# A transformer block on one core: the second attention tile turned and stored in halves, its low part taken ahead of a maximum, and finished rows added ahead of a turning

## The chip, the cores and the metric

The program runs on one core of a Trainium2 chip, as one launch. A core has an engine for matrix products (PE; its weight loads are shown apart as PEld), a vector engine (DVE), a scalar engine (ACT), a general engine (POOL) and an engine that mostly issues DMA transfers (SP). Each engine takes its own instructions strictly in order; engines wait for each other through semaphores. ACT also issues transfers (shown as ACTq), in its place between its other instructions. The metric is the device time of the program in microseconds (us). The kernel before took 229.39 us, the median of three runs (228.8 to 229.43).

## The reference

`x` is 2 x 1024 x 256, and everything is float32. With D = 256 and a hidden width of 1024:

```
h   = film(rmsnorm(x), cond)                  # scale and shift from the condition
Q, K, V = h @ q_w + q_b, h @ k_w + k_b, h @ v_w + v_b
attn = softmax(Q K^T / 16)                    # over 1024 keys
x   = x + (attn @ V) @ proj_w + proj_b
h   = film(rmsnorm(x), cond)
out = x + gelu(h @ mlp_w1 + mlp_b1) @ mlp_w2 + mlp_b2
```

## The kernel before, in words

Rows of `x` are handled in 16 tiles of 128 queries (t = 0 to 15, eight for each batch), and in 4 groups of 4 tiles (g = 0 to 3). Every matrix operand is kept as two parts, a high one (HI, rounded to PE's format) and a low one (LO, what is left over), and a product is three passes: LO x HI, HI x LO, HI x HI. So each operand that is made on the way costs one instruction for the high part (mostly on ACT or POOL) and a subtraction on DVE for the low part.

**Attention.** For a tile t, PE computes the scores against 1024 keys into two banks (`scores`, L785). DVE takes the row maximum (`row_maximum`, L652 and L655), ACT the exponentials (`exp`, L425). The probabilities have to be turned before PE can use them: DVE turns blocks of 32 x 32 (`turn_blocks`, L669 to L672) into `turned[t % 2]` (`turned` for even tiles, a part of `raw` for odd ones), ACT issues a store of that to DRAM (`store_turned`, L443 to L448), SP loads it back with the blocks at their new places (four transfers, L237, into `keys_first[t % 2]`), ACT rounds it to the high part (`crossed_hi`, L436), DVE subtracts for the low part (`crossed_lo`, L677), and PE multiplies with V (`attention`, L859). The scores of tile t and the attention of tile t - 4 alternate on PE (LAG = 4).

What sets the order is the code of each engine, written out by hand. On ACT the loop over t has, for t = 4: `crossed_hi(1)`, `exp(4)`; and at the end of t = 3: `exp(3)`, `store_turned(3)`. On DVE the loop has for t = 3: `turn_blocks(2)`, `crossed_lo(0)`, `row_maximum(3)`, `turn_blocks(3)`; for t = 4: `row_maximum(4)`, `crossed_lo(1)`, `add_attention(0)`, a piece of the second film's sums (L530), `turn_blocks(4)`; and so on for each later t. PE waits with the scores of tile t for the exponentials of tile t - 2, since these two share banks.

Tile 0 is special: it is turned in two halves (L669, L670), stored in two halves (L443, L445, each with a semaphore of its own), and SP loads its first two quarters when the first half is out.

**MLP.** For a group g PE runs over 8 hidden tiles m: `hidden(g, m)` (L785), ACT applies gelu twice (L501: in full and rounded), DVE subtracts (`gelu_low`, L731), and PE multiplies with the second weight two steps later (`project_hidden`, L906 to L914) into four banks, one for each tile of the group. When group g - 1 has its last product, DVE adds the four banks to `x_rows` (`finished_rows`, two instructions a tile, L750 and L752), and only then may PE's `project_hidden(g, 0)` write these banks anew (it waits for `rows_done`, tile by tile). The normed rows of the next group are turned by DVE (`turn_rows`, L559), stored by SP (L244), loaded back (L248), scaled by ACT (`columns_after`, L470, after the gelu of m = 5), rounded by POOL (L291) and split by DVE (`low_columns`, L573). At the border of two groups DVE's order is `gelu_low(g, 0)`, `turn_rows(g + 1)`, `finished_rows(g - 1)`, `gelu_low(g, 1)`. That happens for g = 1 and g = 2; for g = 3 there is nothing left to turn.

Of the kernel before, what the change touches and what calls it, by code (L numbers as in the profile page):

```python
# [47 lines left out]
def film_block_kernel(nc, x, vectors, rows, qk_weights, vp_weights, k_w, film1_wT, film2_wT, out_bias,  # L48
                      mlp_w1, mlp_w2, out):
    B, N, D = x.shape  # L50
# [19 lines left out]
    with ctx:  # L70
# [3 lines left out]
        def sem(name):  # L74
            return ctx.enter_context(nc.semaphore(name))
# [76 lines left out]
        turned_out = [sem("turned_out_even"), sem("turned_out_odd")]  # L152
        keys_in = [sem("keys_in_even"), sem("keys_in_odd")]
        stored = sem("stored")
        first_half_turned, first_half_out = sem("first_half_turned"), sem("first_half_out")
        half_added = sem("half_added")
        rows_turned, rows_out, columns_in = sem("rows_turned"), sem("rows_out"), sem("columns_in")

# [33 lines left out]
        @block.sync  # L192
        def _(sp):
            def load(dst, src, done):
                sp.dma_start(dst, src).then_inc(done, 16)  # L195

            def load_x(g):
                b, t = divmod(g * GT, KT)
                load(x_rows[:, g * GT:(g + 1) * GT, :], x_v[:, b, t:t + GT, :], x_in[g])

            load(x_rows[:, 0:GT // 2, :], x_v[:, 0, 0:GT // 2, :], x_half_in)
            load(x_rows[:, GT // 2:GT, :], x_v[:, 0, GT // 2:GT, :], x_in[0])
            for e in range(DT):
                load(qk_raw[:, e, :], qk_weights[:, e, :], wqk_in[e])
            load(vcol[:, :], vectors, vec_in)
            load(cond_rows[0], rows[0:B, :].partition_broadcast(P), wide_in)
            load(film_wT[0], film1_wT, film_in[0])
            load(raw[:, QK_END:VP_END], vp_weights, wvp_in)
            load_x(1)
            load(wk, k_w, k_in)  # L210
            load(bias_rows[:, :, :], rows[B:B + 2, :].partition_broadcast(P), k_in)
            load(add_row[:, :, :], out_bias.partition_broadcast(P), rows_in)
            load_x(2)
            load_x(3)
            load(film_wT[1], film2_wT, film_in[1])

            sp.wait_ge(addrow_done, 1)
            load(w1_raw.rearrange("p (t n) -> p t n", t=DT), mlp_w1, w1_in)
            sp.wait_ge(coef_ready, B)
            sp.wait_ge(xT_done, GROUPS)  # L220
            load(cond_rows[1], rows[0:B, :].partition_broadcast(P), wide_in)

            for t in range(TILES):
                if 5 <= t < 9:
                    sp.wait_ge(mlp_ready, t - 4)
                    load(w2_raw[:, (t - 5) * 512:(t - 4) * 512].rearrange("p (t n) -> p t n", n=D),
                         mlp_w2[:, (t - 5) * 2:(t - 4) * 2, :], w2_in[t - 5])
                if t == 0:
                    sp.wait_ge(first_half_out, 16)
                else:  # L230
                    sp.wait_ge(turned_out[t % 2], 16 * (t // 2 + 1))
                if t >= 2:
                    sp.wait_ge(probsT_ready, t - 1)
                for q in range(QT):
                    if t == 0 and q == QT // 2:
                        sp.wait_ge(turned_out[0], 16)
                    sp.dma_start(  # L237
                        keys_first[q * Q:(q + 1) * Q, t % 2, :, :, :].rearrange("p a k n -> p a (k n)"),
                        crossing[t, :, q * KT * Q:(q + 1) * KT * Q].rearrange("(a p) n -> p a n", p=Q),
                    ).then_inc(keys_in[t % 2], 16)  # L240

            def cross_rows(g):
                sp.wait_ge(rows_turned, g)
                sp.dma_start(rows_crossing[g, :, :], turned_rows).then_inc(rows_out, 16)  # L244
                sp.wait_ge(rows_out, 16 * g)
                sp.wait_ge(h_done, DT * (GROUPS + g))
                for q in range(QT):
                    sp.dma_start(  # L248
                        columns_first[q * Q:(q + 1) * Q, :, :, :, :].rearrange("p a d j n -> p a (d j n)"),
                        rows_crossing[g, :, q * GT * DT * Q:(q + 1) * GT * DT * Q].rearrange("(a p) n -> p a n", p=Q),  # L250
                    ).then_inc(columns_in, 16)

            def store_rows(g):
                b, first = divmod(g * GT, KT)
                for j, end in ((0, 2), (2, 3), (3, 4)) if g == GROUPS - 1 else ((0, 2), (2, 4)):
                    sp.wait_ge(rows_done, TILES + g * GT + end)
                    sp.dma_start(out_v[:, b, first + j:first + end, :],
                                 x_rows[:, g * GT + j:g * GT + end, :]).then_inc(stored, 16)

            cross_rows(1)  # L260
            cross_rows(2)
            store_rows(0)
            cross_rows(3)
            for g in range(1, GROUPS):
                store_rows(g)
            sp.wait_ge(stored, 16 * (TILES // 2 + 1))
# [102 lines left out]
        def _(act):  # L369
# [68 lines left out]

            def store_turned(t):

                if t == 0:
                    act.wait_ge(first_half_turned, 1)
                    act.dma_start(crossing[0, :, 0:N // 2], turned[0][:, 0:N // 2]).then_inc(first_half_out, 16)  # L443
                    act.wait_ge(blocks_turned, 1)
                    act.dma_start(crossing[0, :, N // 2:], turned[0][:, N // 2:]).then_inc(turned_out[0], 16)  # L445
                else:
                    act.wait_ge(blocks_turned, t + 1)
                    act.dma_start(crossing[t, :, :], turned[t % 2]).then_inc(turned_out[t % 2], 16)  # L448
# [77 lines left out]
        def _(dve):  # L526
# [131 lines left out]
            def turn_blocks(t):  # L658

                dve.wait_ge(exp_done, t + 1)  # L660
                if t >= 2:
                    dve.wait_ge(turned_out[t % 2], 16 * (t // 2))
                if t == 2:
                    dve.wait_ge(first_half_out, 16)
                by_query = turned[t % 2].rearrange("p (q k n) -> p k q n", q=QT, k=KT)
                by_key = probs[:, t % 2, :].rearrange("p (k q n) -> p k q n", k=KT, q=QT)
                if t == 0:
                    half = QT // 2
                    dve.transpose(by_query[:, :, 0:half, :], by_key[:, :, 0:half, :]).then_inc(first_half_turned, 1)  # L669
                    dve.transpose(by_query[:, :, half:, :], by_key[:, :, half:, :]).then_inc(blocks_turned, 1)  # L670
                else:
                    dve.transpose(by_query, by_key).then_inc(blocks_turned, 1)  # L672
# [16 lines left out]
            for t in range(TILES):  # L689
                if 2 <= t < LAG:  # L690
                    turn_blocks(t - 1)
                if t == TILES - 1:
                    low_columns(GROUPS, slice(0, GW), (0,))
                if t == LAG - 1:
                    crossed_lo(0)
                row_maximum(t)
                if t == 0:
                    turn_blocks(0)
                if t in (1, 2):
                    low_V(GROUPS - 1, range(2 * t - 2, 2 * t))  # L700
                if t == 2:
                    group_terms(GROUPS - 1)
                if t >= LAG:
                    crossed_lo(t - LAG + 1)
                if t == LAG - 1:
                    turn_blocks(t)
                if t >= LAG:
                    add_attention(t - LAG)
                if LAG <= t < LAG + 2 * DT * B:
                    b, k = divmod(t - LAG, 2 * DT)  # L710
                    if t == LAG:
                        dve.wait_ge(film_in[1], 16)
                        dve.wait_ge(wide_in, 32)
                    film_products(1, b, lambda n: h_full[:, 0, 0:D], (k,))
                    if k == 2 * DT - 1:
                        coefficients(1, b)
                if t in (TILES - 5, TILES - 4):
                    normed_rows(GROUPS, 0, range(2) if t == TILES - 5 else range(2, GT))
                if t == TILES - 1:
                    low_columns(GROUPS, slice(0, GW), (1,))  # L720
                if t >= LAG:
                    turn_blocks(t)
# [31 lines left out]
            def mlp(g):  # L754
                for m in range(0 if g else EARLY, HT):
                    gelu_low(g, m)
                    if m == 0 and g + 1 < GROUPS:
                        turn_rows(g + 1)
                    if m == 0:
                        finished_rows(g - 1)  # L760
                    if m == 6 and g + 1 < GROUPS:
                        low_columns(g + (GROUPS + 1), slice(g * GW + GW, g * GW + 2 * GW))
                    if m == HT - 1 and g + 2 < GROUPS:
# [229 lines left out]
```

## Time and profile before

| | |
|---|---|
| median of 3 runs | 229.39 us |
| the profiled execution | 229.35 us, of it 227.5 us from the first to the last instruction |
| busy share of the span | PE 95%, PEld 83%, DVE 67%, ACT 49%, POOL 32% |
| chain that ended last | PE 78%, DVE 12%, DMA 3%, ACT 2%, issue 2%, the rest 1% or less |

A busy share is an average over the whole span. PE is nearly always busy, so a time is gained or lost where PE waits, and the wait views say for whom. DVE's 67% hides that it is nearly full in the first tiles of the attention and half empty in the MLP. The chain that ended last is followed back from the last instruction to what released each step; where it leaves PE, PE stood still. A matmul's shown end is modelled, so what PE loses is best read from the starts of equal pieces of work.

### The profile page before, as it was taken

Reading aid. Unit: us, or ns where it says so; the run is one execution under the profiler, and the core shown is the slowest. Engines: PE = TensorE matmul, PEld = TensorE weight load, DVE = VectorE, ACT = ScalarE, POOL = GpSimd, SP = SyncE. Lnnn points to the kernel's source line nnn. Section 1 sums busy time; section 2 is a strip of 40 time slices with the busy share of each in tenths; the row PEclk is TensorE's granted clock in tenths of the full one; section 3 lists DMA queues with packets and bytes.
Section 4 is the critical chain, followed back from the end, with each engine's and each line's share of the span. In section 5 each row is a group of like instructions: output and inputs, shape, how many; then the busy total and the mean of one; then the engine's idle time right before and its main releaser. Section 6 shows DMA issues by size and latency. Waiting matters only on the chain.

```text
span 227.5 us, 3463 instructions
## 1 busy us (share of the span) xinstructions
PE 215.7 (95%) x1260; PEld 188.1 (83%) x1260; DVE 151.6 (67%) x292; ACT 111.1 (49%) x207; POOL 72.3 (32%) x102
## 2 busy tenths in 40 slices
PE   0898999999999999999999999999999999999994
PEld 0677888897799999999999999888788878889993
DVE  0499875589799998899988973148624852445222
ACT  3157655334633355433368860494449444644440
POOL 1565763001366314752445316046004500200000
PEclk9999999999999999999999999999999999999999
DMA  5994001046866777763566462000610061002002
GB/s 166 339 411 194 3 0 46 0 156 198 274 207 215 250 231 251 232 201 119 173 221 209 133 192 79 3 0 0 225 54 0 6 218 53 3 0 92 0 3 92
DMA packets 18161, 29.86 MB, mean 131 GB/s; under 512 B 2144, under 2 KB 12128, under 8 KB 18016
## 3 DMA queue, kind: packets, MB, share of 16 engines
q1 hardware_dynamic: 15696, 21.25, 29.3%
q10 hardware_dynamic: 2448, 8.39, 9.8%
q8 instruction: 10, 0.16, 0.3%
q14 instruction: 7, 0.06, 0.1%
HBM read 17.58 MB, written 12.06 MB: 130 GB/s over the span
## 4 chain that ended last, share of the span: by engine, by line
PE 78%; DVE 12%; DMA 3%; ACT 2%; issue 2%; SPq 1%; ACTq 1%; DVEq 0%
PE psum L785 34%; PE psum L859 19%; PE psum L914 9%; PE psum L906 5%; PE psum L912 5%; DMA raw<-in_film_wT_dram 3%; PE psum L803 3%; ACT probs L425 2%; PE psum L797 2%; DVE row_max L652 2%; PE psum L777 1%; DVE x_rows L750 1%; SPq L195 1%; DVE raw L672 1%; DVE probsT L677 1%
## 5 line engine op out<-in xcount | busy, mean ns | idle before, releaser
L731 DVE TENSOR_TENSOR G_all<-probs,G_all 128x512 fp32r<-128x512 f32 x32 | 22.6, 717 | 44.4 <-ACT G_all L501 44.4
L859 PEld LDWEIGHTS psum<-V_all,probsT 128*128 128x128 f32 x384 | 47.4, 188 | 2.1 <-DVE probsT L677 0.8
L785 PE MATMUL psum<-hT,w 128*128 128x512 f32 x192 | 49.1, 392 | 0.0
L859 PE MATMUL psum<-V_all,probsT 128*128 128x256 f32 x384 | 48.0, 281 | 0.4 <-DVE probsT L677 0.4
L785 PE MATMUL psum<-hT,G_all 128*128 128x512 f32 x192 | 46.7, 393 | 0.0
L501 ACT ACTIVATE probs<-psum,vcol 128x512 f32<-128x512 f32 x32 | 22.0, 689 | 44.7 <-PE psum L785 44.3
L785 PEld LDWEIGHTS psum<-hT,G_all 128*128 128x128 f32 x192 | 35.0, 188 | 7.3 <-ACT probs L425 0.3
L785 PEld LDWEIGHTS psum<-hT,w 128*128 128x128 f32 x192 | 35.5, 188 | 6.8
L436 ACT CAST probsT<-keys_first 128x1024 fp32r<-128x1024 f32 x16 | 16.8, 1049 | 32.1 <-DVE raw L672 15.5
L341 POOL TENSOR_TENSOR x_rows<-x_rows,add_row 128x256 f32<-128x256 f32 x16 | 11.9, 742 | 63.8 <-DVE probsT L677 63.8
L914 PE MATMUL psum<-w,G_all 128*128 128x512 f32 x84 | 30.5, 398 | 0.0
L912 PE MATMUL psum<-w,G_all 128*128 128x256 f32 x96 | 26.7, 280 | 0.0
L291 POOL TENSOR_SCALAR hT<-h_full 128x512 fp32r<-128x512 f32 x16 | 11.3, 710 | 42.8 <-ACT h_full L470 33.8
L425 ACT ACTIVATE probs<-psum,exp_bias 128x1024 f32<-128x1024 f32 x16 | 17.9, 1121 | 9.6 <-DVE exp_bias L655 9.6
L501 ACT ACTIVATE G_all<-psum,vcol 128x512 fp32r<-128x512 f32 x32 | 21.8, 682 | 0.0
L652 DVE TENSOR_REDUCE row_max<-psum 128x1 f32<-128x1024 f32 x16 | 19.2, 1197 | 3.0 <-PE psum L785 3.0
L677 DVE TENSOR_TENSOR probsT<-keys_first,probsT 128x1024 fp32r<-128x1024 f32 x16 | 19.5, 1220 | 1.6 <-ACT probsT L436 0.9
L914 PEld LDWEIGHTS psum<-w,G_all 128*128 128x128 f32 x84 | 15.8, 188 | 3.7
L912 PEld LDWEIGHTS psum<-w,G_all 128*128 128x128 f32 x96 | 18.1, 189 | 0.9
L335 POOL TENSOR_TENSOR x_rows<-x_rows,add_row 128x256 f32<-128x256 f32 x16 | 13.8, 887 | 3.1 <-DVE xn L550 3.1
L573 DVE TENSOR_TENSOR hT<-h_full,hT 128x512 fp32r<-128x512 f32 x16 | 11.0, 714 | 3.0 <-POOL hT L291 3.0
L906 PEld LDWEIGHTS psum<-w,G_all 128*128 128x128 f32 x96 | 12.4, 191 | 0.5
(74 smaller groups left out, 256.7 us busy)
## 6 DMA issues: line engine op xcount, KB each, us to landing
keys_first<-crossing SPq DMA_DIRECT2D x64, 128.0 KB, 3.0
crossing<-raw ACTq DMA_DIRECT2D x8, 512.0 KB, 3.7
crossing<-turned ACTq DMA_DIRECT2D x7, 512.0 KB, 3.9
out_dram<-x_rows SPq DMA_DIRECT2D x7, 256.0 KB, 3.1
x_rows<-in_x_dram SPq DMA_DIRECT2D x3, 512.0 KB, 9.0
rows_crossing<-raw SPq DMA_DIRECT2D x3, 512.0 KB, 2.6
raw<-rows_crossing SPq DMA_DIRECT2D x12, 128.0 KB, 2.9
raw<-in_film_wT_dram SPq DMA_DIRECT2D x2, 512.0 KB, 8.6
```

Of the source, the lines that this page charges most:

```text
L335: pool.tensor_tensor(row, row, add_row[:, 1, :], ALU.add).then_inc(bias2_added, 1)
L425: act.activation(probs[:, parity, :], psum[:, 2 * parity:2 * parity + 2, :].rearrange("p a n -> p (a n)"), ACT.Exp, bias=exp_bias[:, t:t + ...
L436: act.copy(probsT[:, t % 2, HI, :, :].rearrange("p k (a n) -> p k a n", n=Q), keys_first[:, t % 2, :, :, :].rearrange("p a k n -> p k a n" ...
L501: act.activation(dst, bank(2 + m % 2), ACT.Gelu, bias=vcol[:, B1 + m:B1 + m + 1]).then_inc(gelu_done, 1)
L652: dve.reduce_max(row_max[:, col], psum[:, 2 * parity:2 * parity + 2, :].rearrange("p a n -> p (a n)"), AX_X, negate=True).then_inc(max_don ...
L677: dve.tensor_tensor(lo, keys_first[:, t % 2, :, :, :].rearrange("p a k n -> p k a n"), hi.bitcast(F32), ALU.subtract).then_inc(probsT_read ...
L731: dve.tensor_tensor(gelu[:, m, LO, :], gelu_full[:, m % 2, :], gelu[:, m, HI, :].bitcast(F32), ALU.subtract).then_inc(gelu_ready, 1)
L785: last = pe.matmul(dst, stationary(a, k), moving(b, k), start=(n == len(tiles) * len(PASSES) - 1), stop=(n == 0))
L859: last = pe.matmul(bank(6 + t % 2, D), probsT[:, t % 2, a, k, :], V_all[:, t // KT * KT + k, s, :], start=(n == 0), stop=(n == KT * len(PA ...
L906: last = pe.matmul(bank(4 + j, D), a, w2[:, m, b, :], start=(m == 0 and n == 0), stop=(m == HT - 1 and n == len(PASSES) - 1))
L912: last = pe.matmul(bank(4 + j, D), lo, w2[:, m, HI, :], start=False, stop=False)
L914: last = pe.matmul(bank(4 + j), hi, both, start=False, stop=(m == HT - 1))
```

## The change

Three things are moved. First, tile 1 is turned, stored and loaded in two halves as tile 0 is, with a semaphore for each parity. Second, on DVE `crossed_lo(1)` stands ahead of `row_maximum(4)` and not behind it. Third, in the MLP `finished_rows(g - 1)` follows `gelu_low(g, 0)` directly, and `turn_rows(g + 1)` comes after `gelu_low(g, 1)`.

```diff
-        first_half_turned, first_half_out = sem("first_half_turned"), sem("first_half_out")
+        first_half_turned = sem("first_half_turned")
+        first_half_out = [sem("first_half_out_even"), sem("first_half_out_odd")]
...
-                if t == 0:
-                    sp.wait_ge(first_half_out, 16)
+                if t < 2:
+                    sp.wait_ge(first_half_out[t], 16)
...
-                    if t == 0 and q == QT // 2:
-                        sp.wait_ge(turned_out[0], 16)
+                    if t < 2 and q == QT // 2:
+                        sp.wait_ge(turned_out[t], 16)
...
             def store_turned(t):
-                if t == 0:
-                    act.wait_ge(first_half_turned, 1)
-                    act.dma_start(crossing[0, :, 0:N // 2], turned[0][:, 0:N // 2]).then_inc(first_half_out, 16)
-                    act.wait_ge(blocks_turned, 1)
-                    act.dma_start(crossing[0, :, N // 2:], turned[0][:, N // 2:]).then_inc(turned_out[0], 16)
+                if t < 2:
+                    act.wait_ge(first_half_turned, t + 1)
+                    act.dma_start(crossing[t, :, 0:N // 2], turned[t][:, 0:N // 2]).then_inc(first_half_out[t], 16)
+                    act.wait_ge(blocks_turned, t + 1)
+                    act.dma_start(crossing[t, :, N // 2:], turned[t][:, N // 2:]).then_inc(turned_out[t], 16)
...
-                if t == 2:
-                    dve.wait_ge(first_half_out, 16)
+                if 2 <= t < 4:
+                    dve.wait_ge(first_half_out[t % 2], 16)
...
-                if t == 0:
+                if t < 2:
                     half = QT // 2
...
-                if t == LAG - 1:
-                    crossed_lo(0)
+                if t in (LAG - 1, LAG):
+                    crossed_lo(t - LAG + 1)
                 row_maximum(t)
...
-                if t >= LAG:
+                if t > LAG:
                     crossed_lo(t - LAG + 1)
...
                     gelu_low(g, m)
-                    if m == 0 and g + 1 < GROUPS:
-                        turn_rows(g + 1)
                     if m == 0:
                         finished_rows(g - 1)
+                    if m == 1 and g + 1 < GROUPS:
+                        turn_rows(g + 1)
```

The changed file has one line more near its top, so its line numbers are one higher.

On DVE, from the turning of tile 3 to the turning of tile 4, the kernel before has (L652 and L655 are the maximum of tile 4, L677 the low part of tile 1):

```order
L672 STREAM_TRANSPOSE raw<-probs 128x8x4x32
L652 TENSOR_REDUCE row_max<-psum 128x1
L655 TENSOR_SCALAR exp_bias<-row_max,key_term 128x1
L677 TENSOR_TENSOR probsT<-keys_first,probsT 128x1024
L683 RECIPROCAL row_inv<-row_sum 128x1
L686 SCALAR_TENSOR_TENSOR x_rows<-psum,row_inv,x_rows 128x256
L530 ISA h_full,film_sum<-raw,xn 128x256
L530 ISA film_sum 128x1
L672 STREAM_TRANSPOSE turned<-probs 128x8x4x32
```

The changed kernel has at the same place on DVE:

```order
L673 STREAM_TRANSPOSE raw<-probs 128x8x4x32
L678 TENSOR_TENSOR probsT<-keys_first,probsT 128x1024
L653 TENSOR_REDUCE row_max<-psum 128x1
L656 TENSOR_SCALAR exp_bias<-row_max,key_term 128x1
L684 RECIPROCAL row_inv<-row_sum 128x1
L687 SCALAR_TENSOR_TENSOR x_rows<-psum,row_inv,x_rows 128x256
L531 ISA h_full,film_sum<-raw,xn 128x256
L531 ISA film_sum 128x1
L673 STREAM_TRANSPOSE turned<-probs 128x8x4x32
```

The low part of tile 1 now directly follows the turning of tile 3; the maximum of tile 4 and all behind it stand after it.

On ACT, from the exponentials of tile 1 to those of tile 4, the changed kernel has (L444 and L446 are the two halves of tile 1, L449 the stores of tiles 2 and 3, L437 the high parts of tiles 0 and 1):

```order
L426 ACTIVATE probs,row_sum<-psum,exp_bias 128x1024
L444 DMA crossing<-raw 128x512
L446 DMA crossing<-raw 128x512
L397 CAST V_all<-psum 128x256 x2
L426 ACTIVATE probs,row_sum<-psum,exp_bias 128x1024
L437 CAST probsT<-keys_first 128x1024
L449 DMA crossing<-turned 128x1024
L426 ACTIVATE probs,row_sum<-psum,exp_bias 128x1024
L449 DMA crossing<-raw 128x1024
L437 CAST probsT<-keys_first 128x1024
L426 ACTIVATE probs,row_sum<-psum,exp_bias 128x1024
```

Only the store of tile 1 differs from before (there it is one transfer of 128x1024); the high part of tile 1 still stands behind the store of tile 3.

On DVE at the border from group 0 to group 1 of the MLP, the kernel before has (L559 turns the rows of group 2, L750 and L752 finish rows of group 0, four pairs of them):

```order
L550 TENSOR_SCALAR xn<-x_rows,rstd 128x256 x4
L731 TENSOR_TENSOR G_all<-probs,G_all 128x512
L559 STREAM_TRANSPOSE raw<-xn 128x8x4x32
L750 TENSOR_TENSOR x_rows<-psum,x_rows 128x256
L752 TENSOR_TENSOR x_rows<-psum,x_rows 128x256
...
L731 TENSOR_TENSOR G_all<-probs,G_all 128x512 x6
```

and the changed kernel:

```order
L551 TENSOR_SCALAR xn<-x_rows,rstd 128x256 x4
L732 TENSOR_TENSOR G_all<-probs,G_all 128x512
L751 TENSOR_TENSOR x_rows<-psum,x_rows 128x256
L753 TENSOR_TENSOR x_rows<-psum,x_rows 128x256
...
L732 TENSOR_TENSOR G_all<-probs,G_all 128x512
L560 STREAM_TRANSPOSE raw<-xn 128x8x4x32
L732 TENSOR_TENSOR G_all<-probs,G_all 128x512 x5
```

The turning has moved behind all eight additions and behind one more subtraction.

## Rows read from the trace of the kernel before

**Rows 1.** Waits, whole span; columns: total us, times, longest us.

```profile
PEld psum L859 <- DVE probsT L677: 0.8, 1, 0.8
PEld psum L911 <- DVE x_rows L752: 0.8, 2, 0.4
```

**Rows 2.** Timeline, 59 to 71 us, PE and PEld; columns: start, duration, instruction, [idle].

```profile
59.08 2.93 PE L785 MATMUL psum<-hT,G_all 128*128 128x512 f32 x12
62.44 2.90 PEld L859 LDWEIGHTS psum<-V_all,probsT 128*128 128x128 f32 x24 [0.85 <-DVE probsT L677]
65.39 2.93 PE L785 MATMUL psum<-hT,G_all 128*128 128x512 f32 x12
67.92 3.03 PEld L859 LDWEIGHTS psum<-V_all,probsT 128*128 128x128 f32 x24
70.99 2.94 PE L785 MATMUL psum<-hT,G_all 128*128 128x512 f32 x12
```

**Rows 3.** Timeline, ACT, 57 to 61 us.

```profile
57.19 1.12 ACT L425 ACTIVATE probs<-psum,exp_bias 128x1024 f32<-128x1024 f32 x1 [2.92 <-DVE exp_bias L655]
59.71 0.33 ACTq L448 DMA_DIRECT2D crossing<-raw  x1
60.08 1.05 ACT L436 CAST probsT<-keys_first 128x1024 fp32r<-128x1024 f32 x1 [1.68 <-DMA keys_first<-crossing]
```

**Rows 4.** Timeline, DVE, 55 to 67 us.

```profile
55.64 1.21 DVE L652 TENSOR_REDUCE row_max<-psum 128x1 f32<-128x1024 f32 x1
...
58.43 1.25 DVE L672 STREAM_TRANSPOSE raw<-probs 128x1024 f32<-128x1024 f32 x1 [1.27 <-ACT probs L425]
59.60 1.18 DVE L652 TENSOR_REDUCE row_max<-psum 128x1 f32<-128x1024 f32 x1
...
61.16 1.23 DVE L677 TENSOR_TENSOR probsT<-keys_first,probsT 128x1024 fp32r<-128x1024 f32 x1
62.30 0.16 DVE L683 RECIPROCAL row_inv<-row_sum 128x1 f32<-128x1 f32 x1
...
63.41 1.23 DVE L672 STREAM_TRANSPOSE turned<-probs 128x1024 f32<-128x1024 f32 x1
...
66.22 1.23 DVE L677 TENSOR_TENSOR probsT<-keys_first,probsT 128x1024 fp32r<-128x1024 f32 x1 [0.16 <-ACT probsT L436]
```

**Rows 5.** Timeline, ACT, 46 to 53 us: second half of tile 0, exponentials of tile 2.

```profile
46.61 0.99 ACTq L445 DMA_DIRECT2D crossing<-turned  x1
...
52.13 1.12 ACT L425 ACTIVATE probs<-psum,exp_bias 128x1024 f32<-128x1024 f32 x1 [0.41 <-DVE exp_bias L655]
```

**Rows 6.** Instructions of line L448; durations in ns, least, median, most.

```profile
L448 ACTq DMA_DIRECT2D crossing<-raw x8: 326/326/364, 50.7 to 125.0; - x8
```

**Rows 7.** Timeline, border from group 0 to group 1, PE and DVE.

```profile
157.22 1.23 DVE L559 STREAM_TRANSPOSE raw<-xn 128x1024 f32<-128x1024 f32 x1
...
157.68 0.40 PE L914 MATMUL psum<-w,G_all 128*128 128x512 f32 x1
...
158.38 0.38 DVE L750 TENSOR_TENSOR x_rows<-psum,x_rows 128x256 f32<-128x256 f32 x1
```

**Rows 8.** Timeline, border from group 2 to group 3, PE and DVE.

```profile
202.96 0.40 PE L914 MATMUL psum<-w,G_all 128*128 128x512 f32 x1
...
203.39 0.43 DVE L750 TENSOR_TENSOR x_rows<-psum,x_rows 128x256 f32<-128x256 f32 x1 [1.14 <-PE psum L914]
```

**Rows 9.** Timeline, what follows the turning of group 2's rows: SP, DVE, ACT.

```profile
161.12 1.73 SPq L248 DMA_DIRECT2D raw<-rows_crossing  x4
...
161.51 1.28 DVE L731 TENSOR_TENSOR G_all<-probs,G_all 128x512 fp32r<-128x512 f32 x2
...
170.43 1.52 ACT L470 ACTIVATE h_full<-raw,coef 128x512 f32<-128x512 f32 x2
...
173.97 1.29 DVE L573 TENSOR_TENSOR hT<-h_full,hT 128x512 fp32r<-128x512 f32 x2
```

**Rows 10.** Page, DMA issues: times, KB each, median us to landing.

```profile
raw<-rows_crossing SPq DMA_DIRECT2D x12, 128.0 KB, 2.9
```

## The prediction, made before the changed kernel was run

> **What bounds the kernel now.** I read the page first: PE is busy nearly all the time, so only its waits are worth anything. The waits of PE come next. In the part that the change touches they name two places: PE's weight loads for an attention waited once, 0.8 us, for DVE's low part, and the first products of a new MLP group waited twice, 0.4 us each, for DVE's finished rows [rows 1]. The change aims at both.
>
> Then the timeline around each place. The first is the attention of tile 1. Scores of successive tiles start 6.31 us apart across it (59.08 to 65.39) and 5.60 us apart across the next (65.39 to 70.99) [rows 2], so the wait costs 0.71 us. The weight load came at 62.44; one round later it comes 2.53 us behind the scores' start (67.92 less 65.39), so it was due at 61.61 and came 0.83 us late [rows 2]. A delay of a load thus costs 0.12 less than itself.
>
> What was late there? DVE's low part of tile 1 began at 61.16 [rows 4], 0.03 after ACT's high part ended (60.08 + 1.05 = 61.13) [rows 3]. The row of the high part puts ACT's idle time down to the transfer of the keys [rows 3]. But ACT had the store of tile 3 to issue first, which ran until 60.04 [rows 3], and that waits for DVE's turning of tile 3, begun at 58.43 [rows 4]. So the high part could not have begun more than 0.04 us earlier, whenever the keys landed. DVE has no idle time in front of it: the turning of tile 3, the maximum of tile 4 and the low part of tile 1 follow each other closely, and the maximum lies where DVE would otherwise wait for ACT [rows 4].
>
> **Low part ahead of the maximum.** The low part of tile 1 is ready to start at 61.13 in either order, since the order on ACT is unchanged. So the attention of tile 1 starts when it did and its wait of 0.71 us stays. What changes is that DVE stands idle from about 59.60, where the maximum of tile 4 began, to 61.16. I follow the rest with the distances of the rows:
> - The maximum of tile 4 starts where the reciprocal did, at 62.30 [rows 4], 2.70 later than now.
> - From a maximum to its exponentials it is 1.55 (55.64 on DVE to 57.19 on ACT) [rows 3, 4]: 63.85. From exponentials to turning 1.24 (57.19 to 58.43): the turning of tile 4 at 65.09. DVE's own work in between (59.60 to 61.16 and 62.30 to 63.41, together 2.67) would be done at 64.97, so the exponentials decide by a little.
> - That is 1.68 later than the 63.41 of now. From there to the low part of tile 2 it is 2.81 (63.41 to 66.22) [rows 4], through ACT's store and high part: 67.90.
> - From a low part's start to PE's load that waits for it, 1.28 (61.16 to 62.44) [rows 2, 4]: 69.18. The load is due at 67.92 [rows 2], so it is 1.26 late and costs 1.26 less 0.12, which is 1.14 us.
>
> Bounds: 1.68 if none of DVE's small lead absorbs anything, nothing if DVE makes up the delay by tile 2. I take 1.14; every distance in it is a row. After that nothing is late: DVE's round is 5.06 us (61.16 to 66.22) against PE's 5.60, so DVE gains half a microsecond a tile. The loss is not given back, since from here on the rows show PE waiting for work that PE itself has started.
>
> **Tile 1 in halves.** It removes one issue of a store and adds two; SP's four loads of tile 1 start earlier. By the argument above the earlier keys are worth at most 0.04, because ACT reaches them no sooner. The cost is on ACT, between the exponentials of tile 1 and of tile 2. The second half is issued where the whole store is now. An ordinary issue takes 0.33 (eight rows of 0.33 to 0.36) [rows 6]; the second half of tile 0 took 0.99 [rows 5]. ACT has 0.41 us of idle time ahead of the exponentials of tile 2 [rows 5], so the cost is nothing with the ordinary issue and 0.99 less 0.33 less 0.41, or 0.25, with the long one. To that comes the second DVE instruction's start, below 0.1. Those exponentials are on the path (scores of tile 4, turning of tile 2, and so the whole chain above), hence the bounds 0 to 0.35. I take 0.1: the long issue is one row, the short one the rule of a whole line. DVE's added wait, for the first half's transfer ahead of the turning of tile 3, is met well before, since the halves are issued from about 50 us on [rows 6]; the waits on SP hold back nothing but the same tile's loads.
>
> The Trainium skill ("Perfetto Trace Analysis", section DMA Optimizations) says that splitting transfers into smaller ones can let some of the work start sooner when the DMA engines are mostly idle. By that rule the high part of tile 1 would start sooner; by the row it cannot, since ACT's own store ends at 60.04. What it would give is the first rival.
>
> **Finished rows ahead of the turning.** At the border from group 0 to 1 DVE turns from 157.22 on for 1.23 us, and the first addition starts at 158.38, although PE's product for it began at 157.68 [rows 7]: 0.70 later. At the last border, where nothing is turned, DVE waits for PE, and the addition starts 0.43 after the product (202.96 to 203.39) [rows 8]. So the additions start 0.27 sooner at each of two borders. The wait is 0.4 [rows 1], more than 0.27, so all of it counts: 0.54, less a little because DVE's eight additions and not the start are then the limit; I take 0.50. Bounds: 0 and 0.8 (both waits gone).
>
> What moves is the turning with all that hangs on it. It lands behind the eight additions and one subtraction: the pair of subtractions begins at 161.51 and takes 1.28 [rows 9], so the turning starts at about 161.51 - 0.27 + 0.64 = 161.88, 4.66 later. SP's store and four loads go with it: loads from 165.78 to 167.51 instead of 161.12 to 162.85 [rows 9], the last landing 2.9 after its issue [rows 10], between 170.0 and 170.4. ACT wants these columns at 170.43 [rows 9], or 0.27 sooner. So they come just in time or 0.25 late; the low columns on DVE start only at 173.97 [rows 9], 2.02 after ACT's piece ends, with POOL's rounding in between. I cost it at nothing; the cover is ACT's gap and this lead. SP's stores of finished rows stand behind the loads and go later by as much, which nothing waits for until the end. On DVE the second and third subtractions are pushed by less than 1.3 us and have a whole PE step of lead.
>
> **Sum.** 1.14 + 0.1 - 0.50 = +0.74. The profiled execution took 229.35 (its span 227.5 and 1.85 around it), so about 230.1. The median of the runs is 229.39, the same within 0.04.
>
> **Rivals.**
> - *The wait at tile 1 goes.* If ACT's high part is held by the keys, as its row says [rows 3], and can start right after the exponentials of tile 3, the low part is ready when the turning of tile 3 ends at about 59.60. The attention of tile 1 gains its 0.71; the maximum of tile 4 starts at about 60.74, its turning at 63.53, only 0.12 late, which costs nothing. Then -0.71 + 0.1 - 0.50: 228.2. It decides if the high part starts before 59.6. Against it: ACT's issue of the store of tile 3 stands in front, and that waits for the turning which ends at 59.68 [rows 3, 4].
> - *DVE absorbs the idle time.* DVE's rows lie end to end, so I see no room, but the distances were measured at one tile. Then only the other two terms stay: 0.1 - 0.50, so 228.95.
> - *The columns come late.* If turning, store, loads and POOL take more than the lead, PE waits at the start of groups 2 and 3. With half a microsecond each on top of the forecast: 231.1. For it: the margin at ACT is about nothing. Against: the lead of 2.02 on DVE behind it.
>
> **How the numbers follow.** A measurement of this kernel can tell about 0.3%, or 0.69 us, from no change: 228.70 to 230.08. Chances: forecast 0.68, wait gone 0.10, absorbed 0.15, late columns 0.07. The forecast's own span is 229.9 (borders 0.6, halves 0) to 230.6 (halves 0.35, borders 0.3); it straddles the upper bound, and I put 0.43 of it above and 0.25 within. So slower 0.43 + 0.07 = 0.50, same 0.25 + 0.13 = 0.38, faster 0.10 + 0.02 = 0.12. The range 228.8 to 230.9 takes in the absorbed case and both of the forecast's unknowns, and leaves out the wait that goes and late columns.
>
> **What would show it.** The low part of tile 1 still starts near 61.2 with about 1.5 us of DVE idle time ahead of it, put down to ACT's high part; the weight loads for the attention wait twice, some 0.8 us for tile 1 and 1.2 for tile 2; scores of tiles 6 and 7 start about 6.7 us apart. The waits at line L912 (L911 now) fall from 0.4 to about 0.15 each. ACT's scaling of the columns starts within 0.3 us of its old place in the group. It would be wrong if the high part of tile 1 started before 59.6, if no wait appeared at the attention of tile 2, or if PE waited for low columns at the start of group 2.

## The result and the profile after

The changed kernel takes 230.43 us (median of 20 runs, 229.73 to 231.77) against 229.38 of the kernel before in the same rounds. The ratio is 1.0046 with a 95% interval of 1.0034 to 1.0058: slower by 1.05 us, 0.8 to 1.3. The prediction was 230.1 within 228.8 to 230.9, slower with a chance of 0.50.

The waits of PE in the profile after (total us, times, longest us), to be held against [rows 1]:

```profile
PEld psum L860 <- DVE probsT L678: 3.9, 3, 1.5
PEld psum L912 <- DVE x_rows L753: 0.4, 2, 0.2
```

At the MLP borders the waits have halved. At the attention there are now three waits and not one. The timeline of PE shows which, as [rows 2] did (start, duration, instruction, idle before):

```profile
56.65 3.10 PE L860 MATMUL psum<-V_all,probsT 128*128 128x256 f32 x24 [0.66 <-DVE probsT L678]
59.59 2.92 PE L786 MATMUL psum<-hT,G_all 128*128 128x512 f32 x12
63.32 3.11 PE L860 MATMUL psum<-V_all,probsT 128*128 128x256 f32 x24 [0.81 <-DVE probsT L678]
66.27 2.92 PE L786 MATMUL psum<-hT,G_all 128*128 128x512 f32 x12
70.30 3.10 PE L860 MATMUL psum<-V_all,probsT 128*128 128x256 f32 x24 [1.12 <-DVE probsT L678]
73.25 2.93 PE L786 MATMUL psum<-hT,G_all 128*128 128x512 f32 x12
```

Scores of tiles 5, 6 and 7 start at 59.59, 66.27 and 73.25: 6.68 and 6.98 us apart, where before they were 6.31 and 5.60. The wait at tile 2 (1.12 us in the last attention shown) is new, as forecast. The one at tile 0 (0.66 at 56.65) was not forecast, and neither were the 0.37 us by which the distance across tile 1 has grown. DVE over the same stretch, against [rows 4]:

```profile
59.31 1.25 DVE L673 STREAM_TRANSPOSE raw<-probs 128x1024 f32<-128x1024 f32 x1 [1.27 <-ACT probs L426]
62.04 1.23 DVE L678 TENSOR_TENSOR probsT<-keys_first,probsT 128x1024 fp32r<-128x1024 f32 x1 [1.48 <-ACT probsT L437]
63.18 1.22 DVE L653 TENSOR_REDUCE row_max<-psum 128x1 f32<-128x1024 f32 x1
...
65.22 1.11 DVE L531 CUSTOM_DVE_ANT_0 h_full<-raw,xn 128x256 f32<-128x256 f32 x1
...
66.25 1.23 DVE L673 STREAM_TRANSPOSE turned<-probs 128x1024 f32<-128x1024 f32 x1
...
69.02 1.23 DVE L678 TENSOR_TENSOR probsT<-keys_first,probsT 128x1024 fp32r<-128x1024 f32 x1
```

DVE idles 1.48 us ahead of the low part of tile 1, in the place where the maximum of tile 4 was. ACT tells why (against [rows 3]), and shows what is late at tile 0:

```profile
54.28 1.05 ACT L437 CAST probsT<-keys_first 128x1024 fp32r<-128x1024 f32 x1 [1.37 <-DMA keys_first<-crossing]
...
60.59 0.33 ACTq L449 DMA_DIRECT2D crossing<-raw  x1
60.96 1.05 ACT L437 CAST probsT<-keys_first 128x1024 fp32r<-128x1024 f32 x1 [1.68 <-DVE raw L673]
```

The high part of tile 1 stands right behind the store of tile 3, and its idle time is now put down to the turning of tile 3, not to the keys. The high part of tile 0 waited 1.37 us for its keys. In the profile before it did not wait. This needs a caution: the profiled execution after took 231.11 us, 0.68 above the median, that of before 229.35. The spans differ by 229.3 - 227.5 = 1.8 us, more than the medians do. The experiments show that the wait at tile 0 does not come from the three edits: a kernel with only the MLP edit has it, and neither the halves alone nor the order on DVE alone has it. Each kernel was profiled once, so whether it comes and goes from one execution of a program to the next is not shown.

### The profile page after: what moved, and what is told of

Same layout as the page of the kernel before. It is cut to its first block, busy times and chain, and to the rows that moved or that the text cites. A ratio compares the mean times of both kernels' runs of the same rounds, so it can differ in the third digit from the quotient of the medians.

```text
span 229.3 us, 3465 instructions
## 1 busy us (share of the span) xinstructions
PE 215.9 (94%) x1260; PEld 188.2 (82%) x1260; DVE 152.3 (66%) x293; ACT 111.0 (48%) x207; POOL 71.8 (31%) x102
## 4 chain that ended last, share of the span: by engine, by line
PE 77%; DVE 11%; DMA 6%; ACT 2%; SPq 2%; issue 1%; ACTq 0%; DVEq 0%
PE psum L786 34%; PE psum L860 18%; PE psum L915 9%; PE psum L907 5%; PE psum L913 5%; DMA raw<-in_film_wT_dram 3%; PE psum L804 3%; DMA keys_first<-crossing 2%; DVE probsT L678 2%; DVE row_max L653 2%; PE psum L798 2%; DMA crossing<-turned 1%; ACT probsT L437 1%; PE psum L912 1%; PE psum L778 1%
## 5 line engine op out<-in xcount | busy, mean ns | idle before, releaser
L437 ACT CAST probsT<-keys_first 128x1024 fp32r<-128x1024 f32 x16 | 16.8, 1048 | 33.7 <-DVE turned L673 14.1
```

The lines of the kernel that those rows point to most:

```text
L437: act.copy(probsT[:, t % 2, HI, :, :].rearrange("p k (a n) -> p k a n", n=Q), keys_first[:, t % 2, :, :, :].rearrange("p a k n -> p k a n" ...
```

## The experiments

All were timed against the kernel before on the same chip, whose median was 229.71 in the first four and 229.36 in the last three.

**MLP edit alone.** The kernel before with

```diff
-                    if m == 0 and g + 1 < GROUPS:
-                        turn_rows(g + 1)
                     if m == 0:
                         finished_rows(g - 1)
+                    if m == 1 and g + 1 < GROUPS:
+                        turn_rows(g + 1)
```

> The kernel before with the MLP edit alone: finished rows ahead of the turning. Theory A (the prediction's third term): the additions start 0.27 us sooner at two borders, so about 0.5 us faster, 228.9, and the two waits before L911 fall from 0.4 to about 0.15 us each. Rival: the rows of the next group cross too late and the gain is eaten, within 0.1 us of the kernel before.

229.17 us, ratio 0.9977 (0.9959 to 0.9995): 0.53 us faster, 0.1 to 0.9. Its trace has the borders' waits at half, and the wait for the keys of tile 0 as well (waits; then the timelines of ACT and PE):

```profile
PEld psum L911 <- DVE x_rows L752: 0.4, 2, 0.2
```

```profile
46.14 0.33 ACTq L445 DMA_DIRECT2D crossing<-turned  x1
...
53.95 1.05 ACT L436 CAST probsT<-keys_first 128x1024 fp32r<-128x1024 f32 x1 [1.25 <-DMA keys_first<-crossing]
```

```profile
59.25 2.92 PE L785 MATMUL psum<-hT,G_all 128*128 128x512 f32 x12
...
65.92 2.93 PE L785 MATMUL psum<-hT,G_all 128*128 128x512 f32 x12
```

Neither the halves of tile 1 nor the order on DVE are in this kernel, so these do not make that wait. The distance across tile 1 is 6.67 us here, as in the profile after (6.68), so the 0.37 us there come with the late keys of tile 0, not with the change.

**Order on DVE alone.**

```diff
-                if t == LAG - 1:
-                    crossed_lo(0)
+                if t in (LAG - 1, LAG):
+                    crossed_lo(t - LAG + 1)
                 row_maximum(t)
...
-                if t >= LAG:
+                if t > LAG:
                     crossed_lo(t - LAG + 1)
```

> The kernel before with the order on DVE alone: the low part of tile 1 ahead of the maximum of tile 4, tile 1 turned and stored whole. Theory A: DVE idles about 1.5 us before this low part, the attention of tile 1 starts when it did, the attention of tile 2 waits anew, 1.1 us slower (230.5). Theory B (all of the loss is from the halves, which delay the keys of tile 0): no slower than 0.2 us.

231.06 us, ratio 1.0065 (1.0041 to 1.0088): by the ratio 1.5 us slower, 0.9 to 2.0. Theory B falls. PE's timeline:

```profile
59.34 2.93 PE L785 MATMUL psum<-hT,G_all 128*128 128x512 f32 x12
...
65.67 2.89 PE L785 MATMUL psum<-hT,G_all 128*128 128x512 f32 x12
69.73 3.10 PE L859 MATMUL psum<-V_all,probsT 128*128 128x256 f32 x24 [1.17 <-DVE probsT L677]
72.67 2.94 PE L785 MATMUL psum<-hT,G_all 128*128 128x512 f32 x12
```

The distance at tile 1 stays (6.33 against 6.31), that at tile 2 grows from 5.60 to 7.00: 1.40 us lost, where the sum had 1.14. DVE and POOL show what the sum missed:

```profile
64.63 1.12 DVE L530 CUSTOM_DVE_ANT_0 h_full<-raw,xn 128x256 f32<-128x256 f32 x1
```

```profile
64.17 1.29 POOL L323 TENSOR_TENSOR w<-raw,w 128x512 fp32r<-128x512 f32 x1
```

The piece of the second film's sums now runs beside POOL's subtraction for a weight and takes 1.12 us; later pieces take 0.58 or 0.59.

**Halves alone.** The kernel before with tile 1 turned, stored and loaded as tile 0 is (`t == 0` becomes `t < 2` in `store_turned`, `turn_blocks` and SP's loads).

> The kernel before with tile 1 turned, stored and loaded in halves alone. Theory A as predicted (only ACT's second issue costs): 0 to 0.3 us slower, high part of tile 0 starts right after the exponentials of tile 2. Theory A2, formed on the profile of the changed kernel: the halves' packets share the DMA engines with the last loads of tile 0's keys, which then land 0.5 to 1.2 us later; ACT's high part of tile 0 waits for them and the whole costs 0.4 to 0.8 us.

229.71 us, ratio 0.9996 (0.9978 to 1.0013): no change. Theory A2 falls in what it costs: here the high part of tile 0 starts right after the exponentials, at 53.29. The last of tile 0's keys did land later, 3.3 us after its issue against 3.1 in the kernel before, but ACT was not waiting for it. And ACT's timeline bears out the first step of the prediction:

```profile
59.68 0.33 ACTq L449 DMA_DIRECT2D crossing<-raw  x1
60.05 1.05 ACT L437 CAST probsT<-keys_first 128x1024 fp32r<-128x1024 f32 x1 [1.68 <-DVE raw L673]
```

With the halves in, the wait is no longer put down to the keys but to DVE's turning of tile 3, and the high part of tile 1 still starts 0.04 us after ACT has issued the store of tile 3.

**High part ahead of the store.** The changed kernel with

```diff
-                if t >= LAG - 1:
+                if t >= LAG - 1 and t != LAG:
                     crossed_hi(t - LAG + 1)
...
                 exp(t)
+                if t == LAG - 1:
+                    crossed_hi(1)
                 if t in (0, LAG - 1):
                     store_turned(t)
```

> The changed kernel with one more move, on ACT: the high part of tile 1 stands ahead of the store of tile 3. Theory A: it was ACT's order that held the low part of tile 1; the high part now starts as soon as the exponentials of tile 3 are done, the low part right after the turning of tile 3, the waits for the low parts of tiles 1 and 2 go (0.7 and 1.1 to 1.4 us), and the kernel is 1.5 to 2.2 us faster than the changed one, 228.3 to 228.9. Rival (the keys of tile 1 are what is late, as the row of the high part says in the kernel before): less than 0.4 us faster than the changed kernel, since ACT then waits for the keys at the new place.

229.57 us, ratio 0.9986 (0.9965 to 1.0008): level with the kernel before, and by the two ratios 0.6%, or 1.4 us, better than the changed one. PE's and ACT's timelines:

```profile
59.66 2.94 PE L788 MATMUL psum<-hT,G_all 128*128 128x512 f32 x12
...
65.28 2.93 PE L788 MATMUL psum<-hT,G_all 128*128 128x512 f32 x12
69.08 3.11 PE L862 MATMUL psum<-V_all,probsT 128*128 128x256 f32 x24 [0.88 <-DVE probsT L680]
72.03 2.92 PE L788 MATMUL psum<-hT,G_all 128*128 128x512 f32 x12
```

```profile
59.73 1.05 ACT L437 CAST probsT<-keys_first 128x1024 fp32r<-128x1024 f32 x1 [0.75 <-DMA keys_first<-crossing]
```

Half of it is as theory A had it: ACT's order held tile 1, whose wait is gone (5.62 us from 59.66 to 65.28). But the keys come next, 0.75 us after ACT is free, so the maximum of tile 4 is still late and the wait at tile 2 remains (6.75 us). Theory A's time, 228.3 to 228.9, was missed, and its 1.5 to 2.2 us by a little; the rival's limit of 0.4 us was passed clearly, though the wait for the keys that it named is there.

**One film piece moved out of the round of tile 4.** The order on DVE alone, with the first piece in the round of tile 5 and two pieces in that of tile 11.

```diff
+                if t == TILES - 5:
+                    film_products(1, 1, lambda n: h_full[:, 0, 0:D], (2,))
...
-                if LAG <= t < LAG + 2 * DT * B:
-                    b, k = divmod(t - LAG, 2 * DT)
+                if LAG < t < LAG + 2 * DT * B:
+                    b, k = divmod(t - LAG - (t < TILES - 5), 2 * DT)
```

> The run with the low part of tile 1 ahead of the maximum of tile 4 alone, with one piece of the second film's sums (L530) taken out of DVE's round of tile 4 and put into that of tile 11. There the piece took 1.12 us instead of 0.59, beside POOL's subtraction of a weight's low part. Theory A (the piece's longer time made the turning of tile 4, and so the low part of tile 2, later than predicted): the turning of tile 4 now starts when its exponentials are done, some 0.3 us earlier, the distance of the scores of tiles 6 and 7 falls from 7.00 to about 6.7 us, and the kernel loses about 1.1 us to the kernel before instead of 1.4. Rival (the piece is not on the path): distance and time as in that run within 0.1 us.

230.35 us, ratio 1.0043 (1.0027 to 1.0058): 1.0 us slower than the kernel before. The distance at tile 2 is what theory A said:

```profile
66.19 2.89 PE L787 MATMUL psum<-hT,G_all 128*128 128x512 f32 x12
69.97 3.10 PE L861 MATMUL psum<-V_all,probsT 128*128 128x256 f32 x24 [0.89 <-DVE probsT L677]
72.91 2.93 PE L787 MATMUL psum<-hT,G_all 128*128 128x512 f32 x12
```

6.72 us against 7.00. The loss at tile 2 is then 1.12 us, the prediction's 1.14. The whole piece was moved, so the run shows that the piece was on the path; it does not show by itself that POOL made it longer. Between the two kernels' times the intervals overlap, so the trace decides this, not the clock time.

**Maximum of tile 4 into DVE's wait.** The kernel with the high part ahead of the store, and on DVE

```diff
-                row_maximum(t)
+                if t != LAG:
+                    row_maximum(t)
+                if t == LAG - 1:
+                    row_maximum(LAG)
```

> The changed kernel with two more moves: on ACT the high part of tile 1 ahead of the store of tile 3, on DVE the maximum of tile 4 ahead of the turning of tile 3, where DVE waits 1.27 us for the exponentials of tile 3. Theory A (what the change loses is the maximum that no longer fills a wait of DVE): the wait for the low part of tile 2 goes, the wait for that of tile 1 falls to 0.4 or less; 0.3 to 0.7 us faster than the MLP edit alone, about 228.6 against 229.7 of the kernel before. Rival (the keys of tile 1 and the engines' rounds leave no room): no faster than the MLP edit alone.

228.25 us, ratio 0.9953 (0.9940 to 0.9965): 1.1 us faster than the kernel before, and by the two ratios 0.55 us faster than the MLP edit alone, as theory A said. DVE, then PE:

```profile
57.05 1.21 DVE L655 TENSOR_REDUCE row_max<-psum 128x1 f32<-128x1024 f32 x1
58.30 0.27 DVE L658 TENSOR_SCALAR exp_bias<-row_max,key_term 128x1 f32<-128x1 f32 x1
58.49 1.24 DVE L675 STREAM_TRANSPOSE raw<-probs 128x1024 f32<-128x1024 f32 x1
60.08 1.23 DVE L680 TENSOR_TENSOR probsT<-keys_first,probsT 128x1024 fp32r<-128x1024 f32 x1 [0.35 <-ACT probsT L437]
```

```profile
59.05 2.94 PE L791 MATMUL psum<-hT,G_all 128*128 128x512 f32 x12
...
64.67 2.94 PE L791 MATMUL psum<-hT,G_all 128*128 128x512 f32 x12
...
70.28 2.94 PE L791 MATMUL psum<-hT,G_all 128*128 128x512 f32 x12
```

The maximum of tile 4 lies in the 1.27 us in which DVE waited for the exponentials of tile 3; the low part of tile 1 starts at 60.08 and not 61.16. PE's rounds are 5.62 and 5.61: no wait is left at tile 1 or tile 2.

**The same with tile 1 whole.**

> As the run with the maximum of tile 4 ahead of the turning of tile 3 and the high part of tile 1 ahead of the store of tile 3, but with tile 1 turned and stored whole as in the kernel before. Theory A (halves are worth something only where ACT can take the keys at once): the high part of tile 1 waits for keys that land 0.5 us or more later, and the kernel is 0.2 to 0.5 us slower than that run. Rival (halves bring the keys no earlier, since the transfers share the DMA engines): same within 0.2 us.

228.69 us, ratio 0.9969 (0.9956 to 0.9982), 0.44 behind. Its high part of tile 1 starts later than the 59.00 of the kernel with halves, since it waits longer for the keys, 1.33 us and not 0.63:

```profile
59.62 1.05 ACT L436 CAST probsT<-keys_first 128x1024 fp32r<-128x1024 f32 x1 [1.33 <-DMA keys_first<-crossing]
```

Theory A holds: the halves are worth something once ACT can take the keys when they land, and nothing that shows while it cannot. How much is less sure than the 0.44 us of the medians. In PE's timeline

```profile
59.02 2.93 PE L790 MATMUL psum<-hT,G_all 128*128 128x512 f32 x12
...
64.92 2.90 PE L790 MATMUL psum<-hT,G_all 128*128 128x512 f32 x12
```

the distance across tile 1 is 5.90 us against 5.62, which is 0.28. The rest of the difference between the two traces arises at the last two attentions, which this edit does not touch.

## Why the prediction was right

**Direction and size.** The sum was +0.74; measured +1.05 (0.8 to 1.3). The three parts alone gave -0.53, +1.49 and -0.09, together +0.87, so they add up within their intervals. The forecast case is the one that came.

**Low part ahead of the maximum: right mechanism, mis-sized.** All links but one are in the trace after as forecast. From the low part of tile 1 at 62.04 the maximum comes 1.14 later (62.30 less 61.16 in [rows 4]), and from the low part of tile 2 at 69.02 to PE's products is 1.28, as in [rows 2, 4]. The link that failed is the turning of tile 4. I let the exponentials decide "by a little" over DVE's own work, and priced that work at the rows of before. Moved, the film piece ran beside POOL's subtraction, took 0.52 longer, and DVE's work became what decides. Taking the piece away gave 1.12 us; leaving it gave 1.40. So the term was 1.14 and should have been 1.40 at this place. These 0.26 us are most of the 0.31 by which the sum was low; the rest is within the noise.

**The halves: right as far as can be told.** I took 0.1 within 0 to 0.35; measured -0.09, with an interval of -0.5 to +0.3, which cannot tell 0.1 from nothing. The second issue was short, 0.33 to 0.36 in each trace that has it. The rule of the Trainium skill ("Perfetto Trace Analysis", DMA Optimizations) that splitting a transfer can let work start sooner was not borne out in the changed kernel. It was in the last pair of runs: 59.00 against 59.62. The rule speaks of transfers; whether the engine that takes them is free is another question.

**The borders: right.** 0.50 forecast, 0.53 measured. The two waits fell from 0.4 to 0.2 us each, and the turning that moved 4.7 us later cost nothing. PE's pieces on both sides of the border from group 0 to group 1 were, before and then after,

```profile
158.97 1.54 PE L785 MATMUL psum<-hT,w 128*128 128x512 f32 x6
162.11 1.55 PE L785 MATMUL psum<-hT,w 128*128 128x512 f32 x6
```

```profile
161.20 1.54 PE L786 MATMUL psum<-hT,w 128*128 128x512 f32 x6
164.10 1.55 PE L786 MATMUL psum<-hT,w 128*128 128x512 f32 x6
```

They start 2.90 us apart and no longer 3.14. The next border shows the same two distances, so the two together give 0.48 us. ACT's columns read

```profile
172.41 1.52 ACT L471 ACTIVATE h_full<-raw,coef 128x512 f32<-128x512 f32 x2
```

and follow the gelu ahead of them with no wait. The last load lands about 0.2 us earlier: just in time, as worked out.

**The rivals.** That the wait at tile 1 goes was ruled out by the halves alone: the high part moved from 60.08 to 60.05 only. That DVE absorbs the idle time was ruled out by the order alone. Late columns did not happen.

**What the signs missed.** I named two waits of 0.8 and 1.2 us for the loads; the trace has three, 3.9 in all. The third, at tile 0, was in no term, and it makes the one at tile 1 longer. Both are in the MLP edit alone too, which has nothing to do with them. So a comparison of the two profiles by themselves would have charged the change with 0.5 to 0.9 us more: scores of tile 6 start at 65.39 in the profile before, at 66.27 in that after, and at 65.92 in that of the MLP edit alone.

## What to carry to other kernels

An instruction that fills another one's wait is free only there: before moving it back, find what the other waits for, and on the waiting engine read also the issues that stand in the queue, since a store's issue can hold work that the trace puts down to a transfer. A wait on an in-order engine is the place to put work into; the maximum of tile 4 in DVE's 1.27 us, with the high part ahead of the store on ACT, gave what moving the low part was meant to give. And single profiles of two kernels can differ by more than a change of half a per cent is worth; part the change and time the parts.

## What the runs showed of the hardware

**A long issue that helps.** ACT's issue of the second half of tile 0 took 0.99 to 1.46 us in six of nine profiles and 0.33 in three. In just those three (the changed kernel, the MLP edit alone, the film piece moved) the high part of tile 0 waited 1.25 to 1.40 us for its keys, and in the other six not at all. With the short issue ACT runs on sooner, and the store of tile 1 is issued sooner (50.07 in the MLP edit alone, 50.96 with the order on DVE alone), while the keys of tile 0 are still being loaded. The last of these loads then landed 3.9 to 4.0 us after its issue. It took 3.3 where the first half of tile 1's store was issued 0.1 us behind it, and 3.0 to 3.1 where the whole store came about 0.65 us behind it. That the transfers share the DMA engines fits this, but no run took one of them away.

What goes with a long issue can be seen in the DMA records. A transfer of 16 KB of instructions (queue q8, kind "instruction") falls there in every trace. In the six it had begun 0.1 to 0.3 us before ACT's issue did, and the issue ended 0.37 to 0.38 us after the transfer did: in the kernel before it ran from 46.27 to 47.22, the issue from 46.61 to 47.60. In the three it began 0.1 to 0.2 us after the issue, which was short. That the fetch holds the issue is not shown, since no run moved it, and some issues of ACT that began during such a fetch stayed short (0.33 us at 72.54 in the changed kernel).

**DVE beside POOL.** The film piece took 1.10 to 1.12 us in the three traces in which it ran beside POOL's subtraction (changed kernel, order alone, high part ahead), and 0.58 or 0.59 in the others. The Trainium skill ("Perfetto Trace Analysis", Optimizing Scalar/DVE Operations) says that the two engines share a read port of their memory. These three agree, and so does a `gelu_low` of the kernel before, which took 1.01 us beside POOL's additions to `x_rows` (at 156.28) and 0.69 without POOL (at 165.00). But in the same kernel the film piece overlapped one such addition and kept 0.59. So an overlap does not always show, as far as POOL's roughly recorded spans can tell, and no run took POOL's instruction away.
